# Two layer norms applied on ScalarE, three steps moved by a slot, in a state-space kernel on one core

**Trace summary.** The page is one execution under the profiler, slowest core; times in us unless marked ns, Lnnn a source line. Parts: engine busy times, 40 slices in busy tenths (PEclk is TensorE's granted clock), DMA queues, the critical chain, the costliest instruction groups (busy, mean ns, idle before and its releaser), DMA issues.

```text
span 2193.4 us, 24806 instructions
## 1 busy us (share of the span) xinstructions
PE 1699.3 (77%) x7460; PEld 815.7 (37%) x7460; DVE 1927.9 (88%) x2928; ACT 1510.6 (69%) x1894; POOL 726.5 (33%) x602
## 2 busy tenths in 40 slices
PE   6777788877887877787877887877887877778764
PEld 3333343433443433343433343443343433334222
DVE  4698899999899899999988989889999999998884
ACT  3687677677777677777667777677777677777650
POOL 4332324333223333233433233333233433232311
PEclk9888889888888888888988888888888888898766
DMA  4676676666666666667666666666666666667650
GB/s 116 170 181 161 157 179 163 172 166 158 160 178 166 162 174 156 164 169 176 171 168 151 163 162 175 162 167 156 162 168 177 173 173 153 167 161 183 167 147 15
DMA packets 92691, 353.58 MB, mean 161 GB/s; under 512 B 9387, under 2 KB 43898, under 8 KB 59408
## 3 DMA queue, kind: packets, MB, share of 16 engines
q1 hardware_dynamic: 89488, 349.90, 63.3%
q0 software_dynamic: 3072, 2.10, 0.5%
HBM read 307.14 MB, written 50.33 MB: 163 GB/s over the span
## 4 chain that ended last, share of the span: by engine, by line
DVE 48%; PE 23%; issue 10%; DMA 8%; ACT 8%; SPq 1%; POOL 1%; DVEq 0%; POOLq 0%; ACTq 0%
DVE g_ps L927 18%; DVE h L941 15%; PE pj L760 7%; DMA rt<-ln_rows 7%; DVE xc L886 5%; PE v_ps L624 4%; PE pj L702 3%; ACT dec L471 2%; PE pj L726 2%; PE y_ps L643 2%; PE pj L683 2%; DVE st L859 2%; ACT L588 1%; DVE dl L896 1%; DVE x L866 1%
## 5 line engine op out<-in xcount | busy, mean ns | idle before, releaser
L941 DVE SCALAR_TENSOR_TENSOR h<-xr,bs,g_ps 128x512 f32<-128x512 f32 x1024 | 719.9, 745 | 18.2
L471 ACT ACTIVATE dec<-v_ps 128x1024 f32<-128x1024 f32 x512 | 523.3, 1022 | 274.3 <-PE v_ps L624 273.9
L927 DVE TENSOR_TENSOR g_ps<-dec,h 128x1024 f32<-128x1024 f32 x512 | 657.8, 1285 | 33.2 <-ACT dec L475 7.8
L624 PE MATMUL v_ps<-rt,sel_v 72*128 72x512 bf16 x1024 | 355.4, 433 | 248.0 <-ACT dec L471 191.4
L475 ACT ACTIVATE dec<-dec 128x1024 f32<-128x1024 f32 x512 | 539.0, 1053 | 0.0
L643 PE MATMUL y_ps<-h,cw 128*32 128x512 f32 x2048 | 314.3, 689 | 173.5 <-DVE h L941 173.3
L624 PEld LDWEIGHTS v_ps<-rt,sel_v 72*128 72x128 bf16 x1024 | 67.9, 100 | 621.6 <-issue 509.7
L702 PE MATMUL pj<-w_eff,xc 128*128 128x512 f32 x512 | 247.1, 628 | 0.0
L371 POOL TENSOR_TENSOR ve<-mv,ln_eps 128x2 f32<-128x2 f32 x32 | 33.7, 1053 | 516.3 <-DVE mv L862 516.3
L886 DVE SCALAR_TENSOR_TENSOR xc<-xi,conv_w_sb,xc 128x256 f32<-128x256 f32 x384 | 188.4, 558 | 0.0
L396 POOL TENSOR_TENSOR dx<-xr_sb,d_rep 128x512 f32<-128x512 f32 x64 | 90.2, 1410 | 291.8 <-PE y_ps L643 291.0
(11 more groups left out here) (104 smaller groups left out, 2069.0 us busy)
## 6 DMA issues: line engine op xcount, KB each, us to landing
xr<-x_rows SPq DMA_DIRECT2D x256, 1024.0 KB, 7.2
ln_rows<-ln_parts SPq DMA_DIRECT2D x64, 384.0 KB, 8.0
rt<-ln_rows SPq DMA_DIRECT2D x256, 96.0 KB
x_rows<-xr_sb SPq DMA_DIRECT2D x64, 256.0 KB, 7.4
out<-e SPq DMA_DIRECT2D x64, 128.0 KB
w_in_sb<-in_w_in SPq DMA_DIRECT2D x1, 1024.0 KB, 4.8
xr<-in_w_xd_t SPq DMA_DIRECT2D x1, 1024.0 KB, 7.7
xr<-in_w_dt SPq DMA_DIRECT2D x1, 1024.0 KB, 10.1
```

The source lines that it names most:

```text
L471: act.activation(dec[:, p % DEC_RING, :, :], v_ps[:, :, :], ACT.Exp).then_inc(v_taken, 1)
L624: last = pe.matmul(v_ps[:, i, :], sel_v[:, :, :].rearrange("p n b -> p (n b)"), rt[:, s % RING, 2 * k + i, :], start=True, stop=True)
L927: dve.tensor_tensor(g_ps[:, :, :], dec[:, p % DEC_RING, :, :], h[:, s % HALF, 2 * k:2 * k + 2, :], ALU.mult)\
L941: dve.scalar_tensor_tensor(out=h[:, hf, q, :], in0=xr[:, s % RING, q, :], scalar=bs[:, n % 2, step, q:q + 1], in1=g_ps[:, q % 2, :], op0=A ...
```

**Starting point.**

- Time, median of three runs: 2191.33 us (2188.05 to 2195.82)
- The profiled execution: its own time, and the span of its records: 2195.24 us, 2193.4 us
- Busy: VectorE: 1927.9 us, 88%
- Busy: TensorE products: 1699.3 us, 77%
- Busy: ScalarE: 1510.6 us, 69%
- Busy: GpSimd: 726.5 us, 33%
- DMA, mean rate: 161 GB/s
- Granted TensorE clock, mean: 0.851
- Chain that ended last: VectorE 48%, TensorE 23%, issue 10%, DMA 8%, ScalarE 8%

**Computes.**

```python
h = embedding[x]                                  # 64 sequences x 128 steps x 256
h = h + ssm(layernorm(h))
h = h + quantized_ffn(layernorm(h))               # x/scale to the grid, times scale, @ w.T + bias

def layernorm(x): return (x - mean(x)) / sqrt(var(x) + 1e-5)

def ssm(x):                                       # D_INNER 512, 16 states
    x_inner, z = split(x @ W_in)
    x_conv = silu(causal_conv4(x_inner) + conv_b)
    delta, B, C = split(x_conv @ W_xproj)
    delta = softplus(delta @ W_dt + b_dt)
    for t: state = exp(delta[t] * A) * state + B[t] * x_conv[t]
           y[t] = sum(state * C[t]) + x_conv[t] * D
    return (y * silu(z)) @ W_out
```

**Patch.**

- VectorE no longer applies the norms (`tensor_scalar` with mean and reciprocal deviation, two calls of 128x256 for each norm). It makes `-mean * rstd` (128x2) at the places where it applied them, and ScalarE computes `rstd * e + (-mean * rstd)`, two calls of 128x256 for each norm: the first at offset -17, the second at 17.
- The block scales, made in slot 16 right after the second norm, stand in slot 17, and the rounding to the grid with its two GpSimd steps goes from slots 16 and 17 to 17 and 18.
- `add_out` (the sum of the layer's output, and the statistics for the second norm) stays in slot 15, but behind `decay(s, 0)` and two `add_input`.
- The logarithm of the window's second tile (`ln_delta(n, 1)`), its split into three parts and its store stand one slot earlier.
- The copy of six history columns goes from GpSimd to a DMA that SyncE issues in the same slot number.

```diff
@@ SyncE
+            def keep_history(n):
+                sp.wait_ge(conv_done, DT * (n + 1))
+                sp.dma_start(xi[:, :, 0:HIST], xi[:, :, WT:WT + HIST]).then_inc(hist_kept, 16)
-                n = window_at(s, 0)
+                n = window_at(s, -1)
                 if n is not None:
                     store_ln(n, 1)
+                n = window_at(s, -10)
+                if n is not None:
+                    if n + 1 < W:
+                        keep_history(n)
@@ GpSimd
-                n = window_at(s, 16)
+                n = window_at(s, 17)
                 if n is not None:
                     to_block_units(n)
-                n = window_at(s, 17)
+                n = window_at(s, 18)
                 if n is not None:
                     from_block_units(n)
...
-                n = window_at(s, -10)
-                if n is not None:
-                    keep_history(n)
+                n = window_at(s, -2)
+                if n is not None:
+                    split_ln(n, 1)
                 n = window_at(s, 15)
                 if n is not None:
                     ln2(n)
-                n = window_at(s, -1)
-                if n is not None:
-                    split_ln(n, 1)
@@ ScalarE
+            def ln1_apply(n):
+                act.wait_ge(ln1_shift, n + 1)
+                if n:
+                    act.wait_ge(xt_ready, n)
+                for j in range(NT):
+                    act.activation(x_hat[:, j, :], e[:, n % E_RING, j, :], ACT.Identity, bias=nb1[:, j:j + 1],
+                                   scale=rs1[:, j:j + 1]).then_inc(ln1_done, 1)
+
+            def ln2_apply(n):
+                act.wait_ge(ln2_shift, n + 1)
+                if n:
+                    act.wait_ge(t2_ready, n)
+                for j in range(NT):
+                    act.activation(x2[:, j, :], e[:, n % E_RING, j, :], ACT.Identity, bias=nb2[:, j:j + 1],
+                                   scale=rs2[:, j:j + 1]).then_inc(ln2_done, 1)
...
                 n = window_at(s, -15)
                 if n is not None:
                     copy_xt(n)
+                n = window_at(s, -17)
+                if n is not None:
+                    ln1_apply(n)
+                n = window_at(s, 17)
+                if n is not None:
+                    ln2_apply(n)
...
-                n = window_at(s, -1)
+                n = window_at(s, -2)
                 if n is not None:
                     ln_delta(n, 1)
@@ VectorE
-            def ln_apply(dst, src, mv, rs, done):
-                for j in range(NT):
-                    dve.tensor_scalar(dst[:, j, :], src[:, j, :], mv[:, j, 0:1], rs[:, j:j + 1],
-                                      ALU.subtract, ALU.mult).then_inc(done, 1)
+            def shift(dst, mv, rs, done):
+                dve.scalar_tensor_tensor(out=dst[:, :], in0=mv[:, :, 0], scalar=-1.0, in1=rs[:, :],
+                                         op0=ALU.mult, op1=ALU.mult).then_inc(done, 1)
...
             def ln1_b(n):
                 dve.wait_ge(ln1_rstd, n + 1)
                 if n:
-                    dve.wait_ge(xt_ready, n)
-                ln_apply(x_hat, e[:, n % E_RING, :, :], mv1, rs1, ln1_done)
+                    dve.wait_ge(ln1_done, NT * n)
+                shift(nb1, mv1, rs1, ln1_shift)
...
             def ln2_b(n):
                 dve.wait_ge(ln2_rstd, n + 1)
                 if n:
-                    dve.wait_ge(t2_ready, n)
-                ln_apply(x2, e[:, n % E_RING, :, :], mv2, rs2, ln2_done)
+                    dve.wait_ge(ln2_done, NT * n)
+                shift(nb2, mv2, rs2, ln2_shift)
+
+            def block_scales(n):
                 dve.wait_ge(ln2_done, NT * (n + 1))
...
-                n = window_at(s, 15)
-                if n is not None:
-                    add_out(n)
                 n = window_at(s, 16)
                 if n is not None:
                     ln2_b(n)
                 n = window_at(s, 17)
+                if n is not None:
+                    block_scales(n)
+                n = window_at(s, 18)
                 if n is not None:
                     to_grid(n)
...
                     spread_bc(n)
+                n = window_at(s, 15)
+                if n is not None:
+                    add_out(n)
                 n = window_at(s, 4)
                 if n is not None:
                     gate(n, 0)
```

More of the change, by code:

```diff
@@ L108, in mamba_fp6_tower @@
         rs1 = sb("rs1", [P, NT])
+        nb1 = sb("nb1", [P, NT])
+        nb2 = sb("nb2", [P, NT])
         st2 = sb("st2", [P, NT, 6])
@@ L166, in mamba_fp6_tower @@
         ln1_done = sem("ln1_done")
+        ln1_shift = sem("ln1_shift")
+        ln2_shift = sem("ln2_shift")
         xt_ready = sem("xt_ready")
@@ L373, in ln2 @@
                 pool.tensor_tensor(rs2[:, :], ve2[:, :], neg_half[:, :], ALU.pow).then_inc(ln2_rstd, 1)
-            def keep_history(n):
-                pool.wait_ge(conv_done, DT * (n + 1))
-                pool.tensor_copy(xi[:, :, 0:HIST], xi[:, :, WT:WT + HIST]).then_inc(hist_kept, 1)
             def split_ln(n, j):
@@ L487, in copy_xi @@
                 if n:
-                    act.wait_ge(hist_kept, n)
+                    act.wait_ge(hist_kept, 16 * n)
                 else:
```

**Estimate beforehand.** VectorE bounds the steady round; the later projection cancels the moved add's 2.7 us, leaving 0.8 us gained against a 1 to 1.5 us wait. Sum: 0.3 to 1 us longer over 32 windows, 10 to 30 us: 2207 us, likely 2140 to 2240.

**Outcome.** New time over old: 1.0595, so slower.

The changed kernel takes 2322.86 us (median, 2319.86 to 2325.79), against 2192.93 us for the kernel before on the same chip: a ratio of 1.0595, 95% interval 1.057 to 1.062. The forecast was 2207 us. The profiled execution has a span of 2320.0 us, 126.6 us more than before.

What follows compares the result with a forecast made beforehand.

Steps and rivals of the forecast that it cites:

- ScalarE's order and the late projection: ScalarE waits 3.5 us at the first norm's shift, so the projection ends about 3 us later, at 1047.5 to 1048.
- That the moved add would give 2.7 us a window and cancel this: At add_out: 2.7 us of scan work a window put ahead of it, cancelled by the projection ending about 3 us later.
- the earlier store of the logarithm off the path: Claim that the earlier logarithm store, like the history DMA, lies off the path through ScalarE, TensorE and VectorE; no size given.
- That nothing else would be late: Whole round: the sum counted only the late projection and a 1 to 1.5 us wait at slot 17's delta.
- The new wait at the delta: VectorE at slot 17's delta: 1 to 1.5 us wait, from TensorE's later work and 1.05 us more on ScalarE.
- The second application gives 0.8 us a window: Second norm's application taken off VectorE: a gain of 0.8 us a window, left after the cancellation.
- The strongest way to the other side: Slack between exponentials and TensorE absorbs ScalarE's shift wait; most add_out wait goes, about 2115 us; faster by over 0.3%: 0.26.

**Why the prediction was wrong.**

The forecast was 2207 us, 14 us more than before; the kernel took 2322.9 us, 130 us more. Two causes make it slower, and each was shown by moving one step. The larger is that ScalarE applies the first norm in a slot of its program that it reaches before VectorE has made the shift (`-mean * rstd`), and it waits there: the exponentials behind it are late, TensorE cannot write the next exponents, and the output projection that VectorE needs ends 3.4 us later in the round that was read. With this application placed one slot later and nothing else changed the kernel took 2235.3 us instead of 2322.9. The other is that the rounding one slot further on makes GpSimd late for the gather behind it: with the gather put first in its slot the kernel took 2265.2 us. With both moves it took 2175.9 us, 147 us less, about the sum of the two.

- **ScalarE's order and the late projection.** The prediction said that ScalarE would wait at the shift, that the next exponential would start 3.4 us later and that the projection would end about 3 us later. Right: in one round of the trace the projection ends 13.1 us after VectorE's `h` updates, against 9.7 before, and 88 us over 32 windows are 2.75 us each.
- **That the moved add would give 2.7 us a window and cancel this.** This step failed. The moved add, the moved logarithm and the history DMA, with the norms left on VectorE, brought 1.3%, about 29 us, where the sum had some 85 for the add alone. The wait at add_out did shrink, by 64 us. But VectorE became 46.5 us busier with the same instructions: the moved split runs on GpSimd beside the convolution (219.0 us, before 188.4) and the decay product (677.8, before 657.8). The prediction had put the earlier store of the logarithm off the path, and gave the split that GpSimd makes of it no price. The Trainium skill, SBUF — State Buffer, Who interferes with whom, says that a VectorE instruction with two SBUF inputs contends with a GpSimd instruction that reads SBUF. This case agrees: the decay product of two SBUF tiles takes 2.18 us beside GpSimd's split and 1.23 us alone.
- **That nothing else would be late.** This step failed, and is worth as much again. The sum asked what the later scales mean for VectorE and not for the engine that waits for the rounding behind them: GpSimd does its steps in order, so the gather goes out only after that wait, which now ends one slot later. In one round the second gather went out 6.6 us ahead of its use, before 9.8. VectorE's wait for the gathered rows went from 19.5 to 66.6 us, and with the gather put first it was 13.9 and the kernel 58 us faster. Together, 56 us too much credit and 58 us left out are 114 of the 116 us by which the forecast missed; this is bookkeeping, in which what the remaining terms missed nearly cancels.
- **The new wait at the delta.** The prediction had 1 to 1.5 us a window there, behind ScalarE's second application. The size was nearly right, the place was not: VectorE stops earlier, at the gate (`y` times `silu(z)`) in the middle of slot 16, for TensorE's sum over the states, which stands behind the projection and the product for delta (66.1 us in all, 1.85 us in the round read). It isn't caused by ScalarE's late exponentials, as it stayed at 63.5 us when ScalarE applied the first norm a slot later. Two parts of the change make it together. Before, VectorE came to the gate 11.8 us after the start of add_out and TensorE's sum was there after 8.8, so there were 3 us to spare; the 2.7 us of scan work moved ahead of add_out used them up, and the work taken out of slot 16, norm and scales, then turned into a wait. (The first of the two parts is read from the timelines; no run put add_out back alone.) With these put back (and the first norm still on ScalarE, a slot later) the gate waits 13.2 us and VectorE is 27 us busier than with both norms on ScalarE and the gather first, and the time is the same within 4 us (2172.6 against 2175.9).
- **The second application gives 0.8 us a window.** It gave nothing, for the reason just told. Without any norm on ScalarE the kernel took 2165.6 us (ratio 0.987 to the kernel before), and with both norms there, the first a slot later and the gather first, 2175.9 (ratio 0.9935).
- **The strongest way to the other side**, ScalarE's wait absorbed by slack between exponentials and TensorE, did not come: TensorE has one buffer of exponents, and in the changed kernel it stood 4.8 us for it in the round read, where it had stood 1.2.
- **The moved logarithm as a cause.** ScalarE waits 133 us for the delta in front of it, the longest new wait of that engine. That wait was no cause of the loss: with logarithm, split and store put back the kernel took 2318.5 us, as the decay product took 32 us less and the wait at add_out was 27 us longer.

Of the moved add, the logarithm and the history DMA no run timed one alone, so the 29 us are theirs together; that the split costs VectorE time is read from the lines of busy time, and not from a kernel in which it alone moved with the norms on VectorE. With the norms on ScalarE, moving logarithm, split and store back did take the 32 us off the decay product.

**What to carry to other kernels.**

When a step goes from the bound engine to one with time to spare, look not at that engine's busy share but at the moment its program reaches the new step, and at what the engine has ready to do behind it: an in-order engine that arrives early stops everything behind, and here one slot later was worth 88 us at no cost. When a step is moved later, follow who waits for it and what that engine has behind its wait, as a gather can hang on a rounding that it has nothing to do with. Work taken from the bound engine is only worth something if it doesn't stand in front of a wait for another chain that ends no sooner. And the length of a wait is not its price: of two new waits of ScalarE, the one of 133 us cost nothing, and the one of 84 us could grow to 145 while the wait at add_out stayed at 136.

**What the runs showed of the hardware.**

- Elementwise work on GpSimd is not free for VectorE. The decay product (128x1024, both inputs in SBUF) takes 1.21 to 1.27 us with no GpSimd instruction beside it and up to 2.30 us when GpSimd's tensor operations run beside it. Its sum over the kernel was 696.4 us in the changed kernel and 664.1 with only the logarithm, its split and its store moved back. The `h` updates, which read one of their two large operands from PSUM, took 719.9 to 720.2 us in all in every one of the kernels.
- The application of a norm with pointer scale and bias, 128x256, takes 593 ns on ScalarE (1.09 us for two in a row) and took 407 to 443 ns on VectorE. The Trainium skill, ScalarE: Activation LUTs, What ACT_TABLE_LOAD costs, gives 280 ns + 0.833 ns per element of a partition with a pointer bias and 93 ns more for each further pointer operand. For this size that is an estimate of 586 ns, and the trace agrees with its 593 ns.
- A tiny VectorE instruction (128x2) is not nothing: the shift takes 169 ns, so that the two shifts give back 10.8 of the 50.3 us that the norms had cost (359 ns and 23.0 us in the kernel with the logarithm put back).
